# New queue orders in the front of a gated-attention and soft-expert kernel, and GpSimd in place of VectorE for one split of its main loop

**Profiler page.** One profiled execution on the slowest core, in us unless ns is written; L12 is line 12 of the kernel. 1 busy time (PEld: TensorE's weight loads), 2 busy tenths in 40 slices (PEclk: granted clock), 3 DMA queues, 4 the chain that ended last, 5 costly groups with the idle time before them and its releaser, 6 DMA issues.

```text
span 213.8 us, 2616 instructions; the slowest of 8 cores (211.3 to 213.8 us)
## 1 busy us (share of the span) xinstructions
PE 180.7 (85%) x856; PEld 143.0 (67%) x856; DVE 127.4 (60%) x270; ACT 106.0 (50%) x221; POOL 97.8 (46%) x99
## 2 busy tenths in 40 slices
PE   1289449239979899999979999799999899999993
PEld 0158137137347687888868878588888688879782
DVE  2997457431874552325997967674529756669522
ACT  4579057923672341228637676133594423855320
POOL 2358354540243770102945878603288322333770
PEclk9999967856999999999979999999999999999999
DMA  5999920000000000191060005501020311120312
GB/s 153 282 258 338 356 92 2 0 0 3 0 0 0 0 0 3 23 323 46 2 236 13 0 0 195 174 30 49 0 52 0 98 49 52 49 49 0 100 52 98
DMA packets 5663, 16.98 MB, mean 79 GB/s; under 512 B 642, under 2 KB 642, under 8 KB 4626
## 3 DMA queue, kind: packets, MB, share of 16 engines
q1 hardware_dynamic: 5648, 16.81, 24.8%
q10 hardware_dynamic: 2, 0.00, 0.0%
HBM read 16.29 MB, written 0.52 MB: 79 GB/s over the span
## 4 chain that ended last, share of the span: by engine, by line
PE 58%; DVE 15%; ACT 15%; issue 6%; DMA 2%; POOL 1%; SPq 0%; ACTq 0%; DVEq 0%
PE bank_logits L965 20%; PE bank_acc L965 9%; PE bank_slots L965 7%; PE bank_slots L1007 4%; PE bank_z L1007 3%; ACT wts_hi L509 3%; DVE wts_lo L270 3%; PE bank_turn L965 3%; PE bank_slots L1102 2%; ACT mu_squares L524 2%; PE bank_turn L1087 2%; DMA mu_squares<-ctx_w 2%; PE bank_turn L1044 2%; DVE wts_hi L802 2%; PE bank_z L965 2%
## 5 line engine op out<-in xcount | busy, mean ns | idle before, releaser
L372 POOL TENSOR_SCALAR w_hi<-w_raw 128x512 fp32r<-128x512 f32 x16 | 10.7, 668 | 36.3 <-PE bank_acc L965 36.2
L965 PE MATMUL bank_logits<-uT_hi,wts_hi 128*128 128x512 f32 x56 | 23.3, 416 | 2.8 <-DVE wts_lo L270 2.8
L264 POOL TENSOR_TENSOR wts_lo<-wts_raw,wts_hi 128x512 fp32r<-128x512 f32 x16 | 20.7, 1315 | 8.7 <-ACT wts_hi L509 8.7
L965 PE MATMUL bank_logits<-uT_hi,wts_lo 128*128 128x512 f32 x56 | 22.4, 400 | 0.0
L965 PE MATMUL bank_logits<-uT_lo,wts_hi 128*128 128x512 f32 x56 | 22.4, 400 | 0.0
L374 POOL TENSOR_TENSOR w_lo<-w_raw,w_hi 128x512 fp32r<-128x512 f32 x16 | 21.1, 1317 | 1.3
L554 ACT ACTIVATE e_hi<-bank_turn 128x512 fp32r<-128x512 f32 x16 | 9.5, 591 | 22.6 <-PE bank_turn L1087 22.6
L965 PE MATMUL bank_logits<-wts_hi,uT_hi 128*128 128x512 f32 x24 | 11.9, 497 | 8.8 <-POOL wts_lo L264 7.3
L360 POOL TENSOR_TENSOR mu_squares<-mu_squares 128x1024 f32<-128x1024 f32 x4 | 9.6, 2396 | 19.5 <-ACT mu_squares L524 19.5
L509 ACT ACTIVATE wts_hi<-wts_raw 128x512 fp32r<-128x512 f32 x32 | 18.3, 617 | 0.0
L547 ACT ACTIVATE eT<-l_scaled,shift,logit_scale 128x512 f32<-128x512 f32 x16 | 13.0, 810 | 7.1 <-DVE l_scaled L747 7.0
(11 more groups left out here) (190 smaller groups left out, 499.6 us busy)
## 6 DMA issues: line engine op xcount, KB each, us to landing
wts_raw<-w SPq DMA_DIRECT2D x4, 1024.0 KB, 12.6
wts_raw<-mu SPq DMA_DIRECT2D x4, 1024.0 KB, 7.8
w_raw<-w SPq DMA_DIRECT2D x16, 256.0 KB, 2.7
mu_squares<-ctx_w SPq DMA_DIRECT2D x4, 256.0 KB, 5.3
b_bc<-b SPq DMA_DIRECT2D x4, 256.0 KB, 12.2
x_own<-x SPq DMA_DIRECT2D x2, 256.0 KB, 5.0
x_rest<-x SPq DMA_DIRECT2D x2, 256.0 KB, 6.8
gam_bet<-gains SPq DMA_DIRECT2D x1, 512.0 KB, 11.6
```

Source lines behind the costliest of these rows:

```text
L264: eng.tensor_tensor(wts_lo[:, place, cols], wts_raw[:, place, cols], wts_hi[:, place, cols].bitcast(F32), ALU.subtract).then_inc(w1_lo_don ...
L372: nc.gpsimd.tensor_scalar(w2_hi[:, e % W2_SLOTS, :], w2_raw[:, e % 2, :], 1.0, 1.0, ALU.mult, ALU.mult).then_inc(w2_hi_done, 1)
L965: ins = nc.tensor.matmul(dst, a, c, start=start and n == 0, stop=stop and n == len(passes) - 1, skip_group_check=not check)
```

**Timings so far.**

| what | value |
|---|---|
| time, median of 3 runs | 216.42 us (215.4 to 224.57) |
| the profiled execution | 215.56 us, span 213.8 us on its slowest core |
| busy TensorE (PE) | 180.7 us, 85% of the span |
| busy VectorE (DVE) | 127.4 us, 60% |
| busy ScalarE (ACT) | 106.0 us, 50% |
| busy GpSimd (POOL) | 97.8 us, 46% |
| chain that ended last, by engine | PE 58%, DVE 15%, ACT 15%, issue 6%, DMA 2% |
| mean granted TensorE clock | 0.952 |

**Reference program.**

```python
# LayerNorm(x) and ctx are rounded to fp8 in blocks of 128; weight = ctx of the same row
x = x + tanh(g0) * einsum('emk,enk->emn', q(layernorm(x)), q(ctx))
x_ln = layernorm(x) * gamma + beta                        # [4, 512, 512]
logits = einsum('bnd,des->bnes', l2norm(x_ln) * scale, l2norm(mu, 0))   # 16 experts x 128 slots
dispatch = softmax(logits, axis=1)                        # over tokens
combine = softmax(logits.reshape(B, N, E * S), axis=-1)   # over slots
slot_in = einsum('bnd,bnes->besd', x_ln, dispatch)
h = gelu(einsum('besd,edh->besh', slot_in, W1) + b1)      # exact gelu
slot_out = einsum('besh,ehd->besd', h, W2) + b2
x = x + tanh(g1) * einsum('bsd,bns->bnd', slot_out, combine)
```

**Modification.** It reorders the queues of the front on SyncE, ScalarE, VectorE, GpSimd and TensorE: the DMA of W1 ahead of later x tiles, the second normalization of tile 0 ahead of the fp8 scale of tile 1 on VectorE, `product(1)` ahead of `project(0, 2)`, tiles 2 and 3 projected alternately, mu of group 1 squared and its high part made in the front. The eight small filler products between `turn_x(0)` and `product(0)` become seven of 512 columns at four places. Two additions of epsilon and the `floor` tile take operands in PSUM (left out below). In the loop `split_eT` goes from VectorE to GpSimd, with two instructions as before, and GpSimd's queue is ordered by expert. `low_mu` of group 2 moves a little on VectorE, and some work of ScalarE to other iterations. What is computed stays the same.

```diff
@@ -216,8 +215,10 @@
 
 
 
+        PROJECT_ORDER = [(0, 0), (0, 1), (0, 2), (1, 0), (1, 1), (1, 2), (2, 0), (3, 0), (2, 1), (3, 1), (2, 2), (3, 2)] + [(t, EARLY) for t in range(NT)]
+
         def nth_project(t, g):
-            return t * EARLY + g if g < EARLY else NT * EARLY + t
+            return PROJECT_ORDER.index((t, g))
 
         def project_bank(t, g):
             return PROJECT_BANKS[nth_project(t, g) % len(PROJECT_BANKS)] if g < EARLY else TURN_BANKS[1]
@@ -297,11 +298,12 @@
             sp.dma_start(x_tile(0), x[0:P, :]).then_inc(x_in[0], 16)
             for k in range(KD):
                 sp.dma_start(row(k), ctx_w[k * P:(k + 1) * P, :]).then_inc(ctx_in[k], 16)
-            for t in range(1, NT):
-                sp.dma_start(x_tile(t), x[t * P:(t + 1) * P, :]).then_inc(x_in[t], 16)
             load_w1(0)
+            sp.dma_start(x_tile(1), x[P:2 * P, :]).then_inc(x_in[1], 16)
             sp.dma_start(gam_bet[:, :, :].rearrange("p a d -> p (a d)"), gains.partition_broadcast(P)).then_inc(gains_in, 16)
             load_w1(1)
+            for t in range(2, NT):
+                sp.dma_start(x_tile(t), x[t * P:(t + 1) * P, :]).then_inc(x_in[t], 16)
             load_w1(2)
             load_mu(0)
             load_b1(0)
@@ -373,6 +375,16 @@
                 pool.wait_ge(w2_hi_done, e + 1)
                 nc.gpsimd.tensor_tensor(w2_lo[:, e % W2_SLOTS, :], w2_raw[:, e % 2, :], w2_hi[:, e % W2_SLOTS, :].bitcast(F32), ALU.subtract).then_inc(w2_split, 1)
 
+            def split_eT(i):
+
+                own = eT[:, i % 2, 0:OWN]
+                pool.wait_ge(exp_done, i + 1)
+                if i >= ET_SLOTS:
+                    pool.wait_ge(z_done, i - ET_SLOTS + 1)
+                nc.gpsimd.tensor_scalar(eT_hi[:, i % ET_SLOTS, :], own, 1.0, 1.0, ALU.mult, ALU.mult).then_inc(eT_hi_done, 1)
+                pool.wait_ge(eT_hi_done, i + 1)
+                nc.gpsimd.tensor_tensor(eT_lo[:, i % ET_SLOTS, :], own, eT_hi[:, i % ET_SLOTS, :].bitcast(F32), ALU.subtract).then_inc(eT_lo_done, 1)
...
@@ -384,11 +396,11 @@
             w_scaled(pool, nc.gpsimd, 1)
             w_scaled(pool, nc.gpsimd, 3)
             w_dequant(pool, nc.gpsimd, 0)
+            low_w1(pool, nc.gpsimd, 0, 0)
             w_dequant(pool, nc.gpsimd, 1)
-            low_w1(pool, nc.gpsimd, 0, 0)
             low_w1(pool, nc.gpsimd, 0, 1)
+            low_w1(pool, nc.gpsimd, 0, 2)
             root(0, 1, x_var_done, x_rstd_done)
-            low_w1(pool, nc.gpsimd, 0, 2)
             root(1, 0, var_done, rstd_done)
             low_w1(pool, nc.gpsimd, 0, 3)
             low_w1(pool, nc.gpsimd, 1, 0)
@@ -416,24 +428,30 @@
             for k in range(KD // 2, KD):
                 low_mu(pool, nc.gpsimd, 1, k)
             split_w2(0)
-            mu_root(1)
-            for k in range(KD // 2):
-                low_w1(pool, nc.gpsimd, 3, k)
-            sum_squares(2)
-            for k in range(KD // 2, KD):
-                low_w1(pool, nc.gpsimd, 3, k)
-            split_w2(1)
-            mu_root(2)
-            for k in range(KD // 2, KD):
-                low_mu(pool, nc.gpsimd, 2, k)
-            for e in range(2, 6):
-                split_w2(e)
-            sum_squares(3)
-            for k in range(KD // 2, KD):
-                low_mu(pool, nc.gpsimd, 3, k)
-            split_w2(6)
-            mu_root(3)
-            for e in range(7, E):
+            for i in range(E):
+                split_eT(i)
+                if i in (0, 1):
+                    for k in (2 * i, 2 * i + 1):
+                        low_w1(pool, nc.gpsimd, 3, k)
+                if i == 2:
+                    split_w2(1)
+                if i == 3:
+                    mu_root(1)
+                if i == 5:
+                    sum_squares(2)
+                if i == 6:
+                    for k in range(KD // 2, KD):
+                        low_mu(pool, nc.gpsimd, 2, k)
+                if i in (7, 11):
+                    mu_root(i // G + 1)
+                if i == 9:
+                    sum_squares(3)
+                if i == 10:
+                    for k in range(KD // 2, KD):
+                        low_mu(pool, nc.gpsimd, 3, k)
+                if i >= 6:
+                    split_w2(i - 4)
+            for e in range(E - 4, E):
                 split_w2(e)
...
@@ -578,66 +596,70 @@
             bound(1)
             scale_blocks(2)
             bound(2)
+            high_w1(0, 0)
+            high_w1(0, 1)
             keep_x(0)
             bound(3)
-            high_w1(0, 0)
-            high_w1(0, 1)
             dequant_w(2)
             high_w1(0, 2)
             high_w1(0, 3)
             centre_x(1)
             high_w1(1, 0)
             high_w1(1, 1)
+            high_w1(1, 2)
+            high_w1(1, 3)
             keep_u(0)
-            keep_own(0)
             scale_blocks(NT + 1)
             bound(NT + 1)
-            high_w1(1, 2)
-            high_w1(1, 3)
-            squares(0)
+            keep_own(0)
             centre_x(2)
-            split_y(0, 0)
-            dequant_x(1)
-            scale_blocks(NT + 2)
-            bound(NT + 2)
             high_w1(2, 0)
             high_w1(2, 1)
-            split_y(0, 1)
+            dequant_x(1)
+            split_y(0, 0)
+            scale_blocks(NT + 2)
             keep_x(1)
-            dequant_x(2)
-            centre_x(3)
+            bound(NT + 2)
             high_w1(2, 2)
             high_w1(2, 3)
+            centre_x(3)
+            split_y(0, 1)
+            dequant_x(2)
+            scale_blocks(NT + 3)
+            keep_x(2)
+            bound(NT + 3)
+            squares(0)
             split_y(0, 2)
-            scale_blocks(NT + 3)
-            bound(NT + 3)
-            keep_x(2)
+            keep_u(1)
+            dequant_x(3)
+            keep_own(1)
+            keep_x(3)
             square_mu(0, 0)
             high_mu(0, 0)
-            dequant_x(3)
-            keep_u(1)
-            keep_own(1)
-            keep_x(3)
+            split_y(1, 0)
             square_mu(0, 1)
             high_mu(0, 1)
             squares(1)
+            split_y(1, 1)
             square_mu(0, 2)
+            keep_u(2)
             high_mu(0, 2)
-            keep_u(2)
-            split_y(1, 0)
             squares(2)
             square_mu(0, 3)
-            split_y(1, 1)
-            high_mu(0, 3)
             split_y(1, 2)
             keep_u(3)
+            high_mu(0, 3)
             squares(3)
             split_y(2, 0)
+            split_y(3, 0)
             split_y(2, 1)
+            split_y(3, 1)
+            keep_lengths()
+            for k in range(KD):
+                square_mu(1, k)
             split_y(2, 2)
-            keep_lengths()
-            split_y(3, 0)
-            split_y(3, 1)
+            for k in range(KD):
+                high_mu(1, k)
             split_y(3, 2)
             nc.scalar.activation(scrap[:, 0, 0:1], mhalf[:, 0:1], ACT.Exp)
 
@@ -656,11 +678,11 @@
                 if LAG <= i < LAG + NT:
                     split_y(i - LAG, EARLY)
                 for k in range(KD):
-                    if i in (0, 4, 9):
+                    if i in (4, 9):
                         square_mu(i // G + 1, k)
-                    if i in (1, 6, 9):
+                    if i in (5, 9):
                         high_mu(i // G + 1, k)
-                    if i == 3:
+                    if i == 1:
                         high_w1(3, k)
             split_e(E - 1)
...
 
             def x_quant(t):
 
@@ -709,8 +731,9 @@
                 dve.wait_ge(x_centred, t + 1)
                 link.then(nc.vector.tensor_reduce(small[:, 0:KD], by_block(row(NT + t)), AX_X, ALU.max, apply_absolute_value=True))
                 dve.wait_ge(x_rstd_done, t + 1)
-                link.then(nc.vector.tensor_scalar(floor[:, t:t + 1], stat[:, 0, t, 7:8], rstd[:, 0, t:t + 1], ACT_EPS, ALU.mult, ALU.mult))
-                link.then(nc.vector.tensor_scalar(small[:, KD:2 * KD], small[:, 0:KD], floor[:, t:t + 1], 1.0 / FP8_MAX, ALU.max, ALU.mult))
+                least = SMALL[:, 64 + t:65 + t]
+                link.then(nc.vector.tensor_scalar(least, stat[:, 0, t, 7:8], rstd[:, 0, t:t + 1], ACT_EPS, ALU.mult, ALU.mult))
+                link.then(nc.vector.tensor_scalar(small[:, KD:2 * KD], small[:, 0:KD], least, 1.0 / FP8_MAX, ALU.max, ALU.mult))
...
@@ -792,16 +815,6 @@
                 cols = slice(g * G, (g + 1) * G)
                 dve.wait_ge(mu_rooted, g + 1)
                 nc.vector.tensor_scalar(logit_scale[:, cols], mu_inv[:, cols], sc_in[:, :], None, ALU.mult).then_inc(mu_scale_done, 1)
-
-            def split_eT(i):
-
-                own = eT[:, i % 2, 0:OWN]
-                dve.wait_ge(exp_done, i + 1)
-                if i >= ET_SLOTS:
-                    dve.wait_ge(z_done, i - ET_SLOTS + 1)
-                nc.vector.tensor_copy(eT_hi[:, i % ET_SLOTS, :], own).then_inc(eT_hi_done, 1)
-                dve.wait_ge(eT_hi_done, i + 1)
```

(75 more changed lines are left out.)

**Predicted.** TensorE, 85% busy, was taken to set the end, its idle time and slow clock mostly in the front. 216.4 less 10.5 (front) and 3.5 (loop) gave 202.4 us, between 197 and 208.

**After the run.** The edit saved 5.3% of the run time.

| | before | after |
|---|---|---|
| median time | 216.15 us (4 runs; 215.88 without one of 224.57) | 204.5 us (4 runs, 204.1 to 205.06) |
| ratio after / before | | 0.9473, 95% interval 0.9422 to 0.9524 |
| span of the profiled core | 213.8 us | 202.6 us (the other cores 196.8 to 201.0) |
| first logits of the loop begin, same core | 93.33 us | 81.88 us |
| from there to the end of the span, same core | 120.5 us | 120.7 us |

Some executions run a few per cent longer because the cores of one die, or of both, are granted a lower clock; the ratios, ranges and medians from here on leave them out, and the kernel before then stands at 215.2 to 216.4 us in every comparison.

A forecast was written before the change was run, and what follows sets the result against it.

The forecast's parts named there:

- Start of the first projection: Front: with fillers before the first product and VectorE's tile order out of the way, it should start about 4.5 us earlier.
- The wait of 7.28 us for the third W1 and the slow clock behind it: Front, TensorE: most of the wait for W1's low part and about 1 us of slow clock come back, 6.5 us.
- up to 1.5 us of new waits: Front: some 1.5 us of the gain may turn into new waits on the second LayerNorm of tiles 1 and 3.
- Front together: Whole front before the loop: a gain of about 9.5 to 12 us, taken as 10.5.
- The loop: Main loop: a gain of 3.5 us from early mu work and the split moved off VectorE.
- 3 us where TensorE waits for the second group's mu: Loop, 105 to 115 us, VectorE 89% busy: early mu and the moved split give back about 3 us.
- 1 us in later gaps: Loop, later gaps: early mu and the split moved off VectorE give back 1 us.
- GpSimd "has room": Loop: GpSimd's split, about 1.0 us for an expert, fits in an expert's 5 to 9 us, feeding a product seven experts later.
- the way to no gain: GpSimd's queue delays exponentials and low parts 1 us per expert, front only trades waits: about 217 us; within 2% had 0.05.

**Why the prediction was right in its total and wrong on the loop.**

The forecast was 202.4 us (197 to 208), faster with 0.93; measured were 204.5 us, 0.9473 of before (0.9422 to 0.9524). The main cause is the front: on the slowest core the first logits of the loop begin 11.4 us earlier (81.9 against 93.3 us), and from there to the end it takes as long as before (120.7 against 120.5 us). With the new front and the early work on the second group's mu, but the split of eT left on VectorE, the kernel took 199.98 us.

- **Start of the first projection, forecast about 4.5 us earlier: 4.9 us on the slowest core (25.8 against 30.7 us), 3.7 us on average over the eight.** The mechanism holds: the fillers ahead of the first product and VectorE's order both held it up. That product's data were not all there earlier, though, as the forecast had it: without the fillers ahead of it, its last six passes still wait 0.56 us for GpSimd. With the old filler products put back it began at 28.6 us, so on that core the fillers hold 2.8 us and the rest of the reorder 2.1 us. With the new fillers the granted clock was 1.00 in the first 4 us of projections; with the old ones it was 0.50.
- **The wait of 7.28 us for the third W1 and the slow clock behind it, forecast 6.5 us less up to 1.5 us of new waits: the net is 6.5 us, made of larger parts.** From the first projection to the first logits it took 56.1 us against 62.6. The wait is gone, and TensorE is busy 2.7 us less in the whole stretch (50.3 against 53.1 us) as its mean clock is 0.97 instead of 0.89, where about 1 us was forecast. But its other waits grew from 2.1 to 5.5 us, 1.85 and 1.87 us of them for tile 3's x and u, where up to 1.5 us was forecast for new waits. With the second product put back behind that projection a wait of 4.3 us returned, the clock fell to 0.57, and the kernel took 211.2 to 211.7 us.
- **Front together: forecast 10.5, measured 11.4 us.**
- **The loop, forecast 3.5 us: 0.2 us longer on the slowest core.** The forecast's two terms, 3 us where TensorE waits for the second group's mu and 1 us in later gaps, belong to the early mu and the split together, and add up to 4; 3.5 was taken. Both were too small: with the early mu and the split on VectorE the loop took 116.8 us against 120.5 (3.7 us), and with the split on GpSimd and that engine's queue corrected 114.5 us (2.3 us more), 6.0 us in all.
- **What failed: GpSimd "has room", so the order of its queue was charged nothing.** The forecast priced the split at 1.0 us for an expert (it took 0.41 and 0.78 us, 1.2 in all), held it against an expert's 5 to 9 us, and named the hold-up by the queue only as the way to no gain, as 1 us in each of 16 experts. What happened was two hold-ups in two places. Two items that others wait for, the root of the second group's norms and the sum of squares of the third, stood behind the split of an expert's eT. They made waits of 1.93 and 1.63 us on TensorE, with a granted clock of 0.71 from 104 to 108 us and 0.57 from 116 to 120 us, behind them, and cost 6.2 us of loop on the slowest core (120.7 against 114.5), just what mu and the split gave. With both items moved ahead and no instruction added or taken the kernel took 197.87 us; with the root alone moved 200.31 us.

So the loop came out 3.7 us worse than forecast (a gain of 6.0 us and a cost of 6.2 stood there instead of 3.5 and 0) and the front 0.9 us better. That the total was near is in part luck: the gain of the loop was undersized and its cost left out, and two errors of opposite sign met. The split by itself, put into the kernel before with its old front, made it slower: 222.44 us, ratio 1.0324 (1.0295 to 1.0353), as the split of expert 0 then stood behind long mu work and held ScalarE's exponentials for 6.6 us.

How the 11.4 us of the front divide is known only in part. The order of the products on TensorE and the filler products were each put back alone (6.7 to 7.2 us and 2.4 us of the kernel's time); VectorE's order and the earlier transfers and high parts of W1 were not.

**What to carry to other kernels.**

When work moves to an engine with spare time, ask not only whether its busy time fits but which short items of its queue others wait for, and what now stands ahead of each. Find the producer (here a root of 1.0 us on 4 columns) and put it ahead of bulk work whose reader comes much later (here seven experts). A hole that comes from a late operand can be filled with other ready work of the same engine, as the second product did here; a filler product costs time where it stands ahead of ready work (2.4 us here). No run left the fillers out, so what the new ones give by themselves is not shown.

**What the runs showed of the hardware that was not expected.**

A TensorE wait cost more than its length on some cores and not on others. After the idle 1.93 us on the profiled core the passes took 0.63 us instead of 0.39; on core 0 of the same execution the same wait (2.0 us) was followed by a clock of 1.00, and that core's loop was 197.3 - 79.7 = 117.6 us against 120.7. The window of 104 to 108 us in the changed kernel, first of the profiled core, then of core 0 (one fence each; the clock is the third number from the end):

```profile
104.00:108.00 4.00, 4.00 (x17) 3.21 (x16) 1.56 (x5) 1.98 (x4) 1.12 (x2) 0.71 0.00 0
```

```profile
104.00:108.00 4.00, 4.00 (x25) 3.44 (x24) 2.91 (x8) 3.64 (x8) 2.10 (x3) 1.00 0.00 0
```

All eight cores have the two waits in the loop, of 1.9 to 2.0 and 1.6 us. Behind them the clock stayed at 1.00 on five cores (loop 117.5 to 117.6 us), fell once on core 1 (119.2 us) and twice on cores 3 and 5 (120.8 and 120.7 us): about 1.6 us for each fall.

Before the change all eight cores had the mean clock 0.952; after it they lie between 0.965 and 0.991 and their spans 5.8 us apart. The reported time is the slowest core's, so it pays for the fall of the clock when one core alone has it. Why one core has it and another does not, the traces do not show.

VectorE's copy in the split was slow only while GpSimd worked. The view of one source line, VectorE's copy of eT in the kernel before:

```profile
L802 DVE CAST wts_hi<-eT x16: 281/294/1176, 98.1 to 193.0; 128x256 fp32r<-128x256 f32 x16
```

Its median is 294 ns and its longest 1176 ns, at 101.56 us, while GpSimd added 1,024 columns of squares from 100.19 to 102.59. Of the 16 copies, the ten that took 0.28 or 0.29 us fell where GpSimd was idle, and the six that took 0.35 to 1.18 us where it was in an instruction. In the Trainium skill, "SBUF — State Buffer", section "SBUF: two separate sides", the first of VectorE and GpSimd to start holds the port pair that they share for its whole instruction, if VectorE's instruction is in a two-port mode (a copy of fp32 within SBUF is) or reads two operands from SBUF. By that rule the row agrees roughly: the longest copy ends at 102.74, 0.15 us after that addition. On GpSimd the same copy took 405 ns and the subtraction 777 ns on average. No run here tried the split with GpSimd otherwise idle.
